# Layer 0's routing done batch by batch inside its attention, the last batch's beside the first expert weights; head steps respaced; layer 1's side work moved

## The chip, the cores and the metric

The kernel runs on one core of a Trainium2 chip. The core has a matrix engine (TensorE, PE in the profile), three engines for element-wise work (VectorE or DVE, ScalarE or ACT, GpSimd or POOL) and an engine that issues DMAs (SyncE or SP). Each has its own instruction stream, and they meet at semaphores. The metric is the device time of one launch in microseconds: 3414.86 us before the change, the median of three runs (3413.18 to 3416.5).

## The reference

Two layers of gated cross-attention and mixture of experts on x of shape (8, 512, 256), in float32:

```python
x = x + jnp.tanh(g_xattn[0]) * _L0_xattn_ref(ctx_1024, _layernorm(x), ...)
x = x + jnp.tanh(g_ffn[0]) * _L0_ffn_ref(_layernorm(x), Wg, w1, w2)
x = x + jnp.tanh(g_xattn[1]) * _L1_xattn_ref(_layernorm(x), ctx_1024, w_q, w_k, w_v, w_o)
x = x + jnp.tanh(g_ffn[1]) * _L1_ffn_ref(_layernorm(x), gate_w, gate_bias, w1, ..., sw3)

def _L0_ffn_ref(x, Wg, w1, w2):
    xr = x.reshape(-1, d)                        # S = 4096 tokens
    E = Wg.shape[1]                              # 16 experts
    C = (S + E - 1) // E                         # 256 places for each
    gate = jax.nn.softmax(xr @ Wg, axis=-1)
    idx = jnp.argmax(gate, axis=1)
    gates_s = jnp.take_along_axis(gate, idx[:, None], axis=1)[:, 0]
    onehot = jax.nn.one_hot(idx, E, dtype=jnp.int32)
    loc = jnp.sum((jnp.cumsum(onehot, axis=0) - 1) * onehot, axis=1)
    valid = loc < C
    loc_pad = jnp.minimum(loc, C)
    dispatched = jnp.zeros((E, C + 1, d)).at[idx, loc_pad].set(xr)[:, :C]
    h = jax.nn.relu(jnp.einsum('ecm,emf->ecf', dispatched, w1))
    expert_out = jnp.einsum('ecf,efm->ecm', h, w2)
    gathered = expert_out[idx, jnp.minimum(loc, C - 1)]
    return (gathered * (gates_s * valid)[:, None]).reshape(x.shape)
```

Layer 0's attention has 8 heads of 128 channels; its keys and values come from the 512 context rows and the 512 normalised rows of x. A token's place in its expert is the number of earlier tokens of all batches that chose the same expert, so the routing of a batch needs the counts of the batches ahead of it, and nothing of the batches behind it. Layer 1's attention has 16 heads of 16 channels.

## The kernel before, in words

Tokens lie on 128 partitions, so a batch has four tiles of 128 tokens (TB = 4) and the whole input 32 (NT). A product in full precision is three products of a high and a low part (`mm3`, L34 to L36): ACT rounds the high part out of PSUM, DVE or POOL subtracts it to get the low part. The program is a row of blocks, with all engines meeting between two of them: layer 0's attention, its routing, its experts, layer 1's attention, its gate, its experts.

Layer 0's attention (`layer0_attention`, L57) takes 8 batches of 8 heads. A step is one head; heads go in pairs, hp 0 to 3, with par 0 and 1, and (hp, par) names a step below. The function `plan` writes the order of a step's work as a string that all engines follow: `scores` (q times k for one tile of queries), `turn` (transposes of the probabilities), `qk` (q and k of the next head), `v` (values of the next pair, in even steps), `fin` (probabilities times values of the head before), `out` (its output projection), and in (3, 1) `pro` (the turned and scaled input of the next batch). Results of qk, v, fin, out and pro go to two PSUM banks `a_pj` in turn; PE may not start a use of a bank before DVE has read it out two uses earlier (semaphore `pj_out`). Beside these, DVE finds the row maxima, and it has per-batch work hung behind `scores1` or `turn0` of named steps: statistics of the next batch at (2, 0) and (2, 1), its normalisation at (3, 0), and `init_acc` at (0, 1). DVE adds the heads' outputs into `a_x_acc`, which SP stores to DRAM at the end of a batch.

The routing block (`layer0_route`) loads all of this back, normalises each batch (`normalise_and_score`: statistics on DVE L707 to L715, the power on POOL L789, z on DVE L850, transposes on PE L822, gate scores on PE L812), and then makes choice, place and row index for all 32 tiles at once with some 35 DVE instructions, each of which waits for the one before (L882 to L970). In `layer0_experts` POOL first issues 32 indirect DMAs that scatter z to its experts' rows (L1064); SP waits for all of them before it loads an expert's rows (L1037), and POOL splits weights (L1069) behind them in its queue. PE turns the rows (L1164), then multiplies, expert by expert.

Layer 1's attention takes 8 batches of 8 head pairs, 64 steps s = 0 to 7 of a batch b. Beside the scores and values of a pair, PE does side work for other batches in a `c_side` bank pair, in the order of a list of names, `TURN`; a use of a bank waits until the use two places ahead in that list has been read out (by DVE's low parts, L1603, or by `finish`, L1645). ACT makes the exponentials (L1519), DVE the row maxima four steps ahead (L1633), POOL the low parts of the probabilities (L1443).

The changed functions, with the line numbers of the profile:

## Time and profile before

| what | us |
|---|---|
| median of three runs | 3414.86 |
| the profiled execution | 3417.44 |
| its span, first to last instruction | 3415.2 |
| PE busy | 3002.8 (88%) |
| DVE busy | 2154.2 (63%) |
| ACT busy | 1771.0 (52%) |
| POOL busy | 1373.1 (40%) |
| layer 0's attention, eight batches | about 85 to 1660 |
| routing and scatters, to the first expert's rows | 1660 to 1783 |
| layer 0's experts | 1783 to 1989 |
| layer 1's attention | 2086 to 2750 |

Two slices lines of the page show the same: PE's busy share by fortieths of the span, and the clock that it was granted, in tenths of full speed. The dip at slices 20 and 21 is the routing.

```profile
PE   5999999999999999999729947999999976899995
PEclk8999999999999999999759967999999967999997
```

The profile is read by stages, since each has another limit: in the two attentions PE is busy nearly all the time and the question is what it waits for; in the stretch from 1660 to 1783 us it mostly idles at the lower of its two clock levels.

### The profile page before, as it was taken

To read this page: it belongs to the slowest core of one execution; us is meant where nothing else is said; L and a number is where in the kernel's file an instruction comes from. 1 tells how busy PE (TensorE), PEld (TensorE's weight loads), DVE (VectorE), ACT (ScalarE), POOL (GpSimd) and SP (SyncE) were. 2 spreads that over 40 slices of the span, in tenths; PEclk is the share of its full clock that TensorE was granted. 3 is DMA by queue.
4 is the path that set the end of the run, shared out by engine and by line. 5 is a ranking of instruction groups with operands and counts; after the bars stand their busy time and mean duration, and the time that the engine had idled before them with its cause. 6 is when DMAs were issued, how large, how long until landed. Compare 5 with 4: busy or idle time off the path is not lost. (4 is left out here: it accounts for less than half of the span.)

```text
span 3415.2 us, 48374 instructions
## 1 busy us (share of the span) xinstructions
PE 3002.8 (88%) x18092; PEld 2455.0 (72%) x18092; DVE 2154.2 (63%) x3635; ACT 1771.0 (52%) x2747; POOL 1373.1 (40%) x1016
## 2 busy tenths in 40 slices
PE   5999999999999999999729947999999976899995
PEld 4878878887887878888629943455555465899995
DVE  5676766767676666766625536777777546566665
ACT  3554545555555455555215515888888822355541
POOL 2111111111111111110144425777777724799986
PEclk8999999999999999999759967999999967999997
DMA  7201010000000001000135543333333114377754
GB/s 234 42 10 32 10 31 10 13 29 10 32 10 29 13 7 34 10 16 4 56 126 201 200 125 101 106 112 112 112 112 94 38 56 154 125 238 225 235 179 140
DMA packets 216245, 292.58 MB, mean 86 GB/s; under 512 B 19555, under 2 KB 158978, under 8 KB 216032
## 3 DMA queue, kind: packets, MB, share of 16 engines
q1 hardware_dynamic: 205536, 260.79, 24.0%
q0 software_dynamic: 10496, 28.92, 2.5%
q8 instruction: 137, 2.24, 0.3%
q14 instruction: 76, 0.62, 0.1%
HBM read 208.06 MB, written 81.53 MB: 85 GB/s over the span
## 5 line engine op out<-in xcount | busy, mean ns | idle before, releaser
L296 POOL TENSOR_TENSOR a_w_stage<-a_w_stage,a_consts 128x256 f32<-128x256 f32 x64 | 39.3, 614 | 1238.6 <-PE a_scores L36 1213.4
L1443 POOL TENSOR_TENSOR c_pT_lo<-c_prob,c_pT_hi 128x1024 fp32r<-128x1024 f32 x192 | 455.4, 2380 | 141.7 <-ACT c_pT_hi L1525 137.5
L378 ACT ACTIVATE a_prob<-a_scores,a_neg_max 128x1024 f32<-128x1024 f32 x256 | 286.0, 1117 | 345.8 <-DVE a_neg_max L471 345.8
L471 DVE TENSOR_REDUCE a_neg_max<-a_scores 128x1 f32<-128x1024 f32 x256 | 310.4, 1213 | 161.7 <-PE a_scores L36 161.6
L371 ACT ACTIVATE a_pT_hi<-a_probT 128x512 fp32r<-128x512 f32 x512 | 279.5, 599 | 188.8 <-PE a_probT L650 188.7
L1633 DVE TENSOR_REDUCE c_neg_max<-c_max 128x2 f32<-128x1024 f32 x248 | 302.5, 1220 | 78.0 <-PE c_max L1839 77.9
L422 DVE TENSOR_TENSOR a_pT_lo<-a_probT,a_pT_hi 128x512 fp32r<-128x512 f32 x512 | 327.9, 682 | 25.8 <-ACT a_pT_hi L371 24.3
L1519 ACT ACTIVATE c_prob<-c_scores 128x1024 f32<-128x1024 f32 x256 | 261.1, 1020 | 98.8 <-PE c_scores L1850 93.4
L650 PE MATMUL a_probT<-k_ident,a_prob 128*128 128x128 f32 x2048 | 269.3, 274 | 45.1 <-DVE a_pT_lo L422 45.1
L650 PEld LDWEIGHTS a_probT<-k_ident,a_prob 128*128 128x128 f32 x2048 | 234.3, 141 | 73.4 <-issue 49.9
L34 PE MATMUL m_h<-m_rT_hi,m_w_hi 128*128 128x256 f32 x880 | 255.5, 290 | 8.4 <-POOL m_w_lo L2214 8.2
L35 PE MATMUL m_h<-m_rT_lo,m_w_hi 128*128 128x256 f32 x880 | 250.4, 285 | 0.0
L36 PE MATMUL m_h<-m_rT_hi,m_w_lo 128*128 128x256 f32 x880 | 250.4, 285 | 0.0
L2214 POOL TENSOR_TENSOR m_w_lo<-m_w_in,m_w_hi 128x1024 fp32r<-128x1024 f32 x82 | 197.2, 2405 | 77.8 <-ACT m_w_hi L2255 76.5
L34 PE MATMUL a_pj<-a_pT_hi,a_v_hi 128*128 128x512 f32 x512 | 207.2, 405 | 14.7 <-DVE a_kvT_lo L422 12.8
L34 PE MATMUL a_scores<-a_kT_hi,a_qT_hi 128*128 128x512 f32 x512 | 208.0, 406 | 8.3 <-DVE a_kT_lo L423 7.6
L1525 ACT ACTIVATE c_pT_hi<-c_prob 128x1024 fp32r<-128x1024 f32 x192 | 203.4, 1060 | 13.8
L36 PE MATMUL a_pj<-a_pT_hi,a_v_lo 128*128 128x512 f32 x512 | 207.3, 405 | 0.0
L35 PE MATMUL a_pj<-a_pT_lo,a_v_hi 128*128 128x512 f32 x512 | 207.3, 405 | 0.0
L35 PE MATMUL a_scores<-a_kT_lo,a_qT_hi 128*128 128x512 f32 x512 | 201.2, 393 | 0.0
L36 PE MATMUL a_scores<-a_kT_hi,a_qT_lo 128*128 128x512 f32 x512 | 200.6, 392 | 0.0
L34 PEld LDWEIGHTS m_h<-m_rT_hi,m_w_hi 128*128 128x128 f32 x880 | 170.4, 194 | 9.5 <-DVE m_rT_lo L2320 8.6
(330 smaller groups left out, 8619.2 us busy)
## 6 DMA issues: line engine op xcount, KB each, us to landing
m_w_in<-L_ffn_w_in SPq DMA_DIRECT2D x117, 512.0 KB, 5.0
e_w_in<-L_ffn_w_in SPq DMA_DIRECT2D x32, 1024.0 KB, 6.8
qk_dram<-c_stage SPq DMA_DIRECT2D x64, 256.0 KB, 3.5
c_q_rows<-qk_dram SPq DMA_DIRECT2D x32, 512.0 KB, 4.6
c_k_rows<-qk_dram SPq DMA_DIRECT2D x32, 512.0 KB, 5.4
rows_in_dram<-a_zero SPq DMA_DIRECT2D x1, 10240.0 KB, 37.7
m_row_in<-rows_in_dram SPq DMA_DIRECT2D x39, 256.0 KB, 5.7
rows_out_dram<-m_res SPq DMA_DIRECT2D x39, 256.0 KB, 4.4
```

Source lines behind the costliest of these rows:

```text
L34: pe.matmul(out, l_hi, r_hi, start=start, stop=False)
L35: pe.matmul(out, l_hi, r_lo, start=False, stop=False)
L36: return pe.matmul(out, l_lo, r_hi, start=False, stop=stop)
L371: a(pT[0][:, 4 * half:4 * half + 4, qt * P:(qt + 1) * P], ps_t[:, half, :].rearrange("p (k q) -> p k q", k=4), ACT.Copy).then_inc(t_hi, 1)
L378: a(prob[:, qt, :], ps_s[:, qt % 2, :], ACT.Exp, bias=neg_max[:, qt:qt + 1], accum_out=row_sum[:, par, qt:qt + 1]).then_inc(exp_done, 1)
L422: return ve.tensor_tensor(out, ps, hi_ap.bitcast(F32), ALU.subtract)
L471: ve.tensor_reduce(neg_max[:, qt:qt + 1], ps_s[:, qt % 2, :], AX.X, ALU.max, negate=True).then_inc(max_done, 1)
L650: last = t.transpose(ps_t[:, half, k * P:(k + 1) * P], prob[:, qt, kt * P:(kt + 1) * P], ident[:])
L1443: g.tensor_tensor(flat(pT[1][:, kt - 1]), flat(prob[:, kt]), flat(pT[0][:, kt - 1]).bitcast(F32), ALU.subtract).then_inc(lo_pool, 1)
L1519: a(flat(prob[:, kt]), flat(ps_s[:]), ACT.Exp).then_inc(exp_done, 1)
L1525: a(flat(pT[0][:, kt - 1]), flat(prob[:, kt]), ACT.Copy).then_inc(hi_act, 1)
L1633: ve.tensor_reduce(two, max_bank(n, qt)[:], AX.X, ALU.max, negate=True).then_inc(max_done, 1)
```

## The change

Three things change in layer 0, and one in layer 1.

1. The routing is cut into functions that take one batch (`route_*`), and `layer0_route` is gone. The routing of batch b-1 runs inside batch b's attention. PE gets four new uses of the `a_pj` banks: `zt0` and `zt1` (the turned z) and `lg0` (the gate scores) in step (1, 1), `cn0` (the counts) in (2, 1). DVE measures and normalises at (0, 1), relates, numbers and chooses at (2, 0), adds up, numbers rows, locates and keeps at (3, 0). POOL does the power at hp 0 and four scatters at hp 3. `x_acc` is doubled and stays in SBUF, so nothing is loaded back; z is one batch long; oT is single. The gate weights are loaded with the constants at the start (13 loads for 12).
2. The last batch's routing stands at the start of the experts' block, beside the first weight loads: DVE does all of it ahead of its first weight split, POOL splits the first weights, then issues four scatters.
3. Odd steps order qk, turn and out otherwise, (3, 1) also its pro; `init_acc` goes to (0, 0), the statistics to (1, 0) and (1, 1), the normalisation of the next batch in pairs of tiles to (2, 1) and (3, 0).
4. In layer 1, PE's first y turn goes from the end of step 6 into step 7; the second y turn and the second ctx turn go behind a product of values; DVE's statistics go tile by tile over steps 3 to 5; ACT normalises two tiles and two tiles in step 6; DVE's `finish` goes ahead of the low part of the first y turn.

The diff, cut to its core:

```diff
+            elif hp == 1 and b:
+                steps = "scores0 turn3 qk0 zt0 scores1 fin0 scores2 fin1 zt1 turn0 scores3 lg0 qk1 turn1 qk2 out0 turn2 out1"
...
-                steps = steps.format("pro2 pro3", "pro0", "pro1 qk0 turn1 qk1 out0 turn2 qk2 out1")
+                steps = "scores0 turn3 pro2 scores1 pro3 fin0 scores2 fin1 pro0 turn0 scores3 pro1 turn1 qk0 qk1 qk2 out0 turn2 out1"
...
+                if hp == 0 and b:
+                    route_inverse_std(route, pool, b - 1)
...
+                if hp == 3 and b:
+                    if b == 1:
+                        pool.wait_ge(cleared, N_CLEARED)
+                    route_scatter(route, pool, b - 1)
...
-                    if (kind, j) == ("scores", 1):
-                        if ahead and hp == 2:
-                            statistics(b + 1, par)
-                        elif ahead and (hp, par) == (3, 0):
-                            normalise(b + 1, (4, 5, 6, 7))
-                        elif (hp, par) == (0, 1):
+
+                    at, after = (hp, par), (kind, j)
+                    if after == ("scores", 1):
+                        if at == (0, 0):
                             init_acc(b)
-                    elif (kind, j) == ("turn", 0):
-                        if ahead and (hp, par) == (2, 1):
+                        elif at == (0, 1) and b:
+                            route_measure(route, dve, b - 1)
+                        elif at == (1, 0) and ahead:
+                            statistics(b + 1, 0)
+                        elif at == (1, 1) and ahead:
                             statistics(b + 1, 2)
-                        elif ahead and (hp, par) == (3, 0):
-                            normalise(b + 1, (0, 1, 2, 3))
+                        elif at == (2, 0) and b:
+                            dve.wait_ge(pj_out, ROUTED[("lg", 0), b - 1])
+                            route_relate(route, dve, b - 1)
+                        elif at == (2, 1) and ahead:
+                            normalise(b + 1, (4, 5))
+                        elif at == (3, 0):
+                            if ahead:
+                                normalise(b + 1, (0, 1))
+                            if b:
+                                dve.wait_ge(pj_out, ROUTED[("cn", 0), b - 1])
+                                route_add_up(route, dve, b - 1)
+                    elif after == ("scores", 2):
+                        if at == (2, 0) and b:
+                            route_number(route, dve, b - 1)
+                        elif at == (3, 0) and b:
+                            route_number_rows(route, dve, b - 1)
+                    elif after == ("turn", 0):
+                        if at == (0, 1) and b:
+                            route_normalise(route, dve, b - 1)
+                        elif at == (1, 0) and ahead:
+                            statistics(b + 1, 1)
+                        elif at == (2, 0) and b:
+                            route_choose(route, dve, b - 1)
+                        elif at == (2, 1) and ahead:
+                            normalise(b + 1, (6, 7))
+                        elif at == (3, 0):
+                            if ahead:
+                                normalise(b + 1, (2, 3))
+                            if b:
+                                route_locate(route, dve, b - 1)
+                    elif after == ("turn", 1) and at == (3, 0) and b:
+                        route_keep(route, dve, b - 1)
...
+def route_measure(r, dve, b):
+    ve, x = r.nc.vector, r.x_acc[:, b % 2]
+    dve.wait_ge(r.step, route_done(r, "carry", b - 1))
+    for t in range(TB):
+        ve.bn_stats(r.stats[:, t, :], x[:, t, :]).then_inc(r.step, 1)
+    for t in range(TB):
+        dve.wait_ge(r.step, route_done(r, "bn0", b) + t)
...
+def route_normalise(r, dve, b):
+    x = r.x_acc[:, b % 2]
+    dve.wait_ge(r.rstd_ready, b + 1)
+    if b:
+        dve.wait_ge(r.scattered, 16 * TB * b)
+    for t in range(TB):
+        r.nc.vector.tensor_scalar(r.z[:, t, :], x[:, t, :], r.mv[:, t, 0:1], r.rstd[:, t:t + 1],
+                                     ALU.subtract, ALU.mult).then_inc(r.step, 1)
+def route_locate(r, dve, b):
+    ve, tiles = r.nc.vector, slice(TB * b, TB * b + TB)
+    dve.wait_ge(r.step, route_done(r, "place", b))
+    ve.tensor_reduce(r.loc[:], r.place[:], AX.X, ALU.add).then_inc(r.step, 1)
+    dve.wait_ge(r.step, route_done(r, "loc", b))
+    ve.tensor_scalar(r.valid[:], r.loc[:], float(C0), None, ALU.is_lt).then_inc(r.step, 1)
...
+def route_keep(r, dve, b):
+    ve, tiles = r.nc.vector, slice(TB * b, TB * b + TB)
+    dve.wait_ge(r.step, route_done(r, "row_i", b))
+    ve.tensor_scalar(r.loc[:], r.loc[:], float(C0 - 1), None, ALU.min).then_inc(r.step, 1)
+    dve.wait_ge(r.step, route_done(r, "kept", b))
+    ve.scalar_tensor_tensor(r.route_row[:, tiles], r.best[:], float(C0), r.loc[:], ALU.mult, ALU.add).then_inc(r.step, 1)
+    dve.wait_ge(r.exp_done, b + 1)
+    ve.tensor_reduce(r.total[:], r.ex[:], AX.X, ALU.add).then_inc(r.step, 1)
+    dve.wait_ge(r.step, route_done(r, "total", b))
...
+def route_scatter(r, pool, b):
+    pool.wait_ge(r.step, route_done(r, "row_i", b))
+    for t in range(TB):
+        at = bass.IndirectOffsetOnAxis(ap=r.row_i[:, TB * b + t:TB * b + t + 1], axis=0)
+        r.nc.gpsimd.indirect_dma_start(r.rows_d, at, r.z[:, t, :], None, bounds_check=E0 * C0 - 1, oob_is_err=False).then_inc(r.scattered, 16)
+def route_score(r, dst, zT):
+    for t in range(TB):
+        for c in range(DC):
+            last = r.nc.tensor.matmul(dst[:, t * E0:(t + 1) * E0], zT[:, c, t * P:(t + 1) * P], r.wg[:, c, :], start=c == 0, stop=c == DC - 1)
+    return last
...
-            for e in range(2):
-                load_w1(e, e)
+            load_w1(0, 0)
+            nc.sync.dma_start(x1v[:, B - 1], route.x_acc[:, (B - 1) % 2]).then_inc(x1_stored, 16)
+            load_w1(1, 1)
             for e in range(2):
                 load_w2(e, e)
-            sp.wait_ge(scattered, 16 * NT)
+            sp.wait_ge(route.scattered, 16 * NT)
...
+                if known(e, 0):
+                    route_scatter(route, pool, B - 1)
...
-            scatter(range(NT))
+            route_inverse_std(route, pool, B - 1)
...
             split_w1(0, 0, 0)
+            route_exponentials(route, act, B - 1)
             split_w1(1, 0, 1)
             split_w2(0, 0, 0)
...
+            route_measure(route, dve, b)
+            route_normalise(route, dve, b)
+            for c in range(DC):
+                dve.wait_ge(last_full, c + 1)
+                ve.tensor_copy(zT[:, c], ps_h[:, c]).then_inc(last_out, 1)
+            dve.wait_ge(last_full, 3)
+            ve.tensor_copy(flat(route.logits[:]), ps_h[:, 2, 0:TB * E0]).then_inc(last_out, 1)
...
+            route_locate(route, dve, b)
+            route_keep(route, dve, b)
             w2_low(0, 0)
...
+            for c in range(DC):
+                route_turn(route, pe, ps_h[:, c], c, B - 1).then_inc(last_full, 1)
+            pe.wait_ge(last_out, 2)
+            route_score(route, ps_h[:, 2], zT).then_inc(last_full, 1)
+            route_count(route, pe, ps_h[:, 3], B - 1).then_inc(last_full, 1)
             turn_rows(0, 0, 0)
...
-                      ("fin", 3, b), ("max", 0, b + 1), ("k", 0, b + 2), ("y", 0, b + 2), ("fin", 4, b), ("y", 1, b + 2), ("k", 1, b + 2)]
+                      ("fin", 3, b), ("max", 0, b + 1), ("k", 0, b + 2), ("fin", 4, b), ("y", 0, b + 2), ("y", 1, b + 2), ("k", 1, b + 2)]
...
-                    normalise(b + 2)
+                    normalise(b + 2, (0, 1))
...
+                if s == 6 and soon:
+                    normalise(b + 2, (2, 3))
...
-                if s == 5 and soon:
-                    measure(b + 2)
+                if s in (3, 4, 5) and soon:
+                    measure(b + 2, ((0, 1), (2,), (3,))[s - 3])
...
-                elif s == 5 and soon:
-                    turn("ctx", 1, b + 2)
                 elif s == 7 and soon:
-                    turn("y", 1, b + 2)
+                    turn("y", 0, b + 2)
 
                 scores(n, 1)
                 if ahead:
                     for_maximum(n + AHEAD, 1)
                 if n:
                     values(n - 1, 2)
+                if s == 5 and soon:
+                    turn("ctx", 1, b + 2)
+                elif s == 7 and soon:
+                    turn("y", 1, b + 2)
                 middle(0)
...
-                elif s == 6 and soon:
-                    turn("y", 0, b + 2)
```

How rows move, in the order of each engine's program. First POOL, between layer 0's attention and the experts' first weights, before; `rn_rstd` is the power, `rows_in_dram` the experts' rows, `e_w_lo` a weight's low part:

```order
L300 TENSOR_TENSOR a_wqk_lo<-a_w_stage,a_wqk_hi 128x512
L69 UNCONDITIONAL_BRANCH
L785 UNCONDITIONAL_BRANCH
L789 TENSOR_TENSOR rn_rstd<-rn_var,k_neg_half 128x4 x8
L748 UNCONDITIONAL_BRANCH
L1056 UNCONDITIONAL_BRANCH
L1064 DMA rows_in_dram<-z,row_i 4096x256 x32
L1069 TENSOR_TENSOR e_w_lo<-e_w_in,e_w_hi 128x2048 x2
L1018 UNCONDITIONAL_BRANCH
```

and after, from the scatters of the last but one batch on:

```order
L308 TENSOR_TENSOR a_wqk_lo<-a_w_stage,a_wqk_hi 128x512
L1112 DMA rows_in_dram<-z,r_row_i 4096x256 x4
L69 UNCONDITIONAL_BRANCH
L1230 UNCONDITIONAL_BRANCH
L1105 TENSOR_TENSOR r_rstd<-r_var,k_neg_half 128x4
L1238 TENSOR_TENSOR e_w_lo<-e_w_in,e_w_hi 128x2048
L1112 DMA rows_in_dram<-z,r_row_i 4096x256 x4
L1238 TENSOR_TENSOR e_w_lo<-e_w_in,e_w_hi 128x2048
L1188 UNCONDITIONAL_BRANCH
```

Of 32 scatters ahead of the first weight split, four are left here, behind it, and the power is that of one batch. Next DVE in step (3, 0), before, from the work behind `turn0` to the first x_acc; `a_y` is the next batch's normalisation, `a_neg_max` a tile's row maxima, `a_v_lo` the low part of values:

```order
L501 TENSOR_SCALAR a_y<-a_x_in,a_mv,a_rstd 128x256 x4
L471 TENSOR_REDUCE a_neg_max<-a_scores 128x1
L423 SCALAR_TENSOR_TENSOR a_kT_lo<-a_pj,a_qk_bias,a_kT_hi 128x512
L422 TENSOR_TENSOR a_v_lo<-a_pj,a_v_hi 128x512
L422 TENSOR_TENSOR a_pT_lo<-a_probT,a_pT_hi 128x4x128 x2
L422 TENSOR_TENSOR a_v_lo<-a_pj,a_v_hi 128x512 x2
L454 SCALAR_TENSOR_TENSOR a_x_acc<-a_pj,a_inv_sum,a_x_acc 128x256 x2
```

and after, from the row maxima on:

```order
L494 TENSOR_REDUCE a_neg_max<-a_scores 128x1
L438 SCALAR_TENSOR_TENSOR a_kT_lo<-a_pj,a_qk_bias,a_kT_hi 128x512
L437 TENSOR_TENSOR a_v_lo<-a_pj,a_v_hi 128x512
L437 TENSOR_TENSOR a_pT_lo<-a_probT,a_pT_hi 128x4x128 x2
L1090 TENSOR_SCALAR r_loc<-r_loc 128x4
L1092 SCALAR_TENSOR_TENSOR route_row<-r_best,r_loc 128x4
L1094 TENSOR_REDUCE r_total<-r_ex 128x4
L1096 RECIPROCAL r_gate<-r_total 128x4
L1098 SCALAR_TENSOR_TENSOR route_w<-r_gate,tg,r_valid 128x4
L1099 COPY r_sums<-r_sums 128x16
L437 TENSOR_TENSOR a_v_lo<-a_pj,a_v_hi 128x512 x2
L469 SCALAR_TENSOR_TENSOR x_acc<-a_pj,a_inv_sum,x_acc 128x256 x2
```

Between the probabilities' low parts of `turn1` and the second of the values' low parts, six small instructions came in, which are `route_keep`; the rows of the attention stand in the order they had. Ahead of the stretch shown, `a_y` has two tiles where it had four, and behind them stand the five instructions of `route_locate`. Last PE in layer 1, from the end of step 6 to the side product in step 7, before; `c_y` are the rows turned for the keys of a later batch, `c_o_raw` sums of values:

```order
L1768 MATMUL c_side<-k_ident,c_y 128x128 x4
L1850 MATMUL c_scores<-c_q_rows,c_k_rows 128x512 x2
L1839 MATMUL c_max<-c_k_rows,c_q_rows 128x512 x2
L1871 MATMUL c_values<-c_pT_hi,c_v_cols 66x512
L1871 MATMUL c_values<-c_pT_lo,c_v_cols 66x512
L1871 MATMUL c_values<-c_pT_hi,c_v_cols 66x512
L1871 MATMUL c_values<-c_pT_lo,c_v_cols 66x512
L1807 MATMUL c_side<-k_ident,c_o_raw 128x66 x4
L1768 MATMUL c_side<-k_ident,c_y 128x128 x4
L1850 MATMUL c_scores<-c_q_rows,c_k_rows 128x512 x2
```

and after:

```order
L2014 MATMUL c_side<-k_ident,c_o_raw 128x66 x4
L1975 MATMUL c_side<-k_ident,c_y 128x128 x4
L2057 MATMUL c_scores<-c_q_rows,c_k_rows 128x512 x2
L2046 MATMUL c_max<-c_k_rows,c_q_rows 128x512 x2
L2078 MATMUL c_values<-c_pT_hi,c_v_cols 66x512
L2078 MATMUL c_values<-c_pT_lo,c_v_cols 66x512
L2078 MATMUL c_values<-c_pT_hi,c_v_cols 66x512
L2078 MATMUL c_values<-c_pT_lo,c_v_cols 66x512
L1975 MATMUL c_side<-k_ident,c_y 128x128 x4
L34 MATMUL c_side<-c_cT_hi,c_wqk_hi 128x512
```

Both turns of `c_y` stand later: the first ahead of the second scores of step 7, the second behind the values that follow those.

## Rows read from the trace of the kernel before

**Rows 1.** The stage of the routing (busy time of each engine, then PEclk, DMA share, GB/s).

```profile
1660.00:1783.00 123.00, 44.41 (x196) 41.32 (x196) 45.88 (x154) 15.92 (x20) 46.59 (x41) 0.51 0.32 107
```

**Rows 2.** Timeline of the routing: start, us, engine, line, operation, [idle before, releaser].

```profile
1658.77 1.66 DVE L454 SCALAR_TENSOR_TENSOR a_x_acc<-a_pj,a_inv_sum,a_x_acc 128x256 f32<-128x256 f32 x4 [1.08 <-PE a_pj L36]
...
1668.14 0.89 DVE L707 BATCH_NORM_STATS2 rn_stats<-rn_x 128x6 f32<-128x256 f32 x2 [7.71 <-DMA rn_x<-x_dram]
...
1670.65 1.02 POOL L789 TENSOR_TENSOR rn_rstd<-rn_var,k_neg_half 128x4 f32<-128x4 f32 x1 [84.47 <-DVE rn_var L715]
...
1673.20 1.37 DVE L850 TENSOR_SCALAR z<-rn_x,rn_mv,rn_rstd 128x256 f32<-128x256 f32 x4
...
1674.72 1.94 PE L822 MATMUL rn_T<-k_ident,z 128*128 128x128 f32 x8 [15.28 <-DVE z L850]
...
1680.22 3.43 PE L812 MATMUL rn_logit<-rn_wg,rn_yT 128*128 128x16 f32 x16
...
1726.28 0.69 DVE L899 COPY r_sums_a<-r_in_tiles 128x512 f32<-128x512 f32 x1 [3.19 <-PE r_in_tiles L944]
...
1733.95 0.19 DVE L964 SCALAR_TENSOR_TENSOR r_row<-r_best,r_loc 128x32 f32<-128x32 f32 x1
...
1735.06 0.25 DVE L970 SCALAR_TENSOR_TENSOR route_w<-r_gate,tg,r_valid 128x32 f32<-128x32 f32 x1
```

**Rows 3.** Timeline from the routing's end to the first expert's rows.

```profile
1735.82 0.89 SPq L1031 DMA_DIRECT2D e_w_in<-L_ffn_w_in  x2
1736.71 1.23 POOL L1064 DMA_INDIRECT rows_in_dram<-z,row_i  x1 [34.08 <-issue]
...
1740.85 1.91 ACT L1087 ACTIVATE e_w_hi<-e_w_in 128x2048 fp32r<-128x2048 f32 x1 [21.05 <-DMA e_w_in<-L_ffn_w_in]
...
1750.59 2.29 DVE L1128 TENSOR_TENSOR e_w_lo<-e_w_in,e_w_hi 128x2048 fp32r<-128x2048 f32 x1 [15.28 <-ACT e_w_hi L1093]
...
1751.02 2.71 POOL L1064 DMA_INDIRECT rows_in_dram<-z,row_i  x1 [0.30 <-issue]
...
1778.30 0.97 POOL L1064 DMA_INDIRECT rows_in_dram<-z,row_i  x1 [0.30 <-issue]
1779.29 9.00 POOL L1069 TENSOR_TENSOR e_w_lo<-e_w_in,e_w_hi 128x2048 fp32r<-128x2048 f32 x2
...
1783.13 1.11 PE L1164 MATMUL e_t<-k_ident,e_rows 128*128 128x128 f32 x4 [57.31 <-DMA e_rows<-rows_in_dram]
```

**Rows 4.** What PE waited for in layer 0's attention: us in total, times, longest.

```profile
PE a_probT L650 <- DVE a_pT_lo L422: 45.1, 26, 2.6
PE a_pj L34 <- DVE a_kvT_lo L422: 23.5, 15, 2.5
PE a_scores L34 <- DVE a_kT_lo L423: 7.6, 8, 1.7
```

**Rows 5.** Timeline of PE in one batch: waits in steps (1, 1), (2, 1), (3, 1).

```profile
1150.61 1.16 PE L650 MATMUL a_probT<-k_ident,a_prob 128*128 128x128 f32 x8 [1.59 <-DVE a_pT_lo L422]
...
1199.87 1.16 PE L650 MATMUL a_probT<-k_ident,a_prob 128*128 128x128 f32 x8 [2.46 <-DVE a_pT_lo L422]
...
1234.82 0.50 PE L34 MATMUL a_pj<-a_pT_hi,a_v_hi 128*128 128x512 f32 x1 [1.82 <-DVE a_kvT_lo L422]
```

**Rows 6.** PE in fin0 and in fin1 of that step (busy, PEclk, DMA share, GB/s).

```profile
1234.82:1239.27 4.45, 4.45 (x13) 0.62 0.10 31
1240.65:1243.47 2.82, 2.82 (x14) 1.00 0.00 0
```

**Rows 7.** What PE waited for in layer 1's attention, 2150 to 2650 us.

```profile
PE c_side L1768 <- DVE c_yT_lo L1603: 12.4, 6, 2.1
PE c_max L1839 <- DVE c_neg_max L1633: 6.9, 5, 1.4
PE c_side L1768 <- DVE c_cT_lo L1603: 6.7, 5, 1.4
PE c_scores L1850 <- ACT c_prob L1519: 1.5, 6, 0.3
```

**Rows 8.** Steps 6 and 7 of one batch of layer 1 (columns as in group 1).

```profile
2315.76:2340.08 24.32, 20.62 (x98) 10.51 (x98) 17.09 (x24) 18.95 (x26) 15.59 (x10) 1.00 0.43 128
```

More of the change, by code:

```diff
@@ L190, in layer0_attention @@
                 KEYS_DONE[n + 1] = START[n] + uses.index(("qk", 2)) + 1
+            for use in (("zt", 1), ("lg", 0), ("cn", 0)):
+                if use in uses:
+                    ROUTED[use, n // 8 - 1] = START[n] + uses.index(use) + 1
             if n:
@@ L258, in batch @@
                     sp.wait_ge(pj_out, OUT_DONE[8 * b - 1])
-                    dma(at(x1v, b - 1), x_acc[:]).then_inc(stored, 16)
+                    dma(at(x1v, b - 1), x_acc[:, (b - 1) % 2]).then_inc(stored, 16)
                 last = known(b, B - 1)
@@ L348, in use_bank @@
                 src = pj[:, bank, :]
-                if kind == "out":
+                if not highs(use):
                     return
@@ L404, in step @@
                         late = None
+                    if b and (hp, par) == (2, 0) and (kind, j) == ("turn", 1):
+                        route_exponentials(route, act, b - 1)
             def pair(b, hp):
@@ L431, in use_bank @@
                     dve.wait_ge(hi_done, k + 1)
-                elif kind == "out":
+                else:
                     dve.wait_ge(pj_full, u + 1)
@@ L909, in places, with __init__ @@
     return b, a
-def layer0_route(nc, x1_dram, wg_d, K, tg, z, row_i, route_row, route_w):
-    with ExitStack() as ctx:
+ROUTE_ORDER = ("bn0", "bn1", "bn2", "bn3", "mv0", "mv1", "mv2", "mv3", "var", "z0", "z1", "z2", "z3", "peak", "rel", "first", "number",
+             "least", "best", "chosen", "sum1", "sum2", "sum3", "sum4", "before", "place", "loc", "valid", "row", "off", "row_i",
+             "kept", "route_row", "total", "gate", "route_w", "carry")
+class Route:
+    def __init__(self, nc, ctx, K, tg, z, x_acc, wg_d, rows_d, route_row, route_w):
         def sb(name, shape, dt=F32):
```

252 lines of the change are left out of this document (160 added, 92 removed).

## The prediction

> **What bounds the kernel now.** I read the busy times by stage first, since each stage has another limit. In the two attentions PE is the bound. Between them lies a stretch of 123 us in which PE is busy for 44.41 us, all at the lower of its two clock levels (granted 0.51), and no other engine for more than 46.59 us [rows 1]. A stretch in which no engine is half busy is a chain: one engine's small step, then the next one's. So the timeline of that stretch came second. It begins when DVE's last addition to x_acc ends, at 1658.77 + 1.66 = 1660.43, and ends when PE turns the first expert's rows, at 1783.13 [rows 2, 3]: 122.70 us. The reader is to see three pieces in it. Up to 1668.14 x is stored and loaded back; up to 1735.31 all 32 tiles are normalised, scored and placed; from 1736.71 to 1779.27 POOL issues 32 scatters, and PE's first rows wait for the last of them. Third came the waits of PE inside the two attentions: there a wait costs its length, because PE has nothing else to do. In layer 0 they are 45.1 + 23.5 + 7.6 = 76.2 us over eight batches, 9.5 a batch [rows 4]; in layer 1 12.4 + 6.9 + 6.7 + 1.5 = 27.5 us over some six [rows 7].
>
> **The routing.** What was one chain over 32 tiles becomes seven chains of four tiles hidden in the attention, and an eighth in the open. Of the eighth I add up the path, from 1660.43 on, to PE's first rows:
>
> - the meeting of the engines between two blocks: 1735.82 - 1735.31 = 0.5 [rows 2, 3];
> - statistics of four tiles, ahead of POOL's power: 1670.65 - 1668.14 = 2.5, of which two of the three small closing instructions go: 2.2; the power 1.02 and its hand-overs: 1.4 [rows 2];
> - z of four tiles 1.4; the eight transposes 1.94 and the rest of the two copies, which are like the 512-column copy of 0.69: 2.8 [rows 2];
> - the scores of four tiles 3.4, their copy and its hand-over 0.5 [rows 2];
> - seven small DVE instructions to the choice. They follow each other by (1735.06 - 1733.95) / 5 = 0.22 on 32 columns [rows 2], and here have 4 or 64: 1.5;
> - counts, two products of 64 columns, and the hand-overs: 1.0, an estimate from the scores' 0.21 a piece;
> - a copy and eleven small instructions up to the row index: 12 x 0.22 = 2.6, and 0.2 to POOL;
> - four scatters. 31 starts from 1736.71 to 1778.30, less the extra 1.73 of the long one, make 1.29 each [rows 3]: 5.1;
> - from the last scatter's end to PE's first rows 1783.13 - 1779.27 = 3.9 [rows 3].
>
> That is 26.5. One more thing belongs to it: of the 32 scatters one took 2.71 instead of 0.97, and it ran beside DVE's 2.29 us subtraction of a weight's low part [rows 3]. In the new order that same subtraction follows DVE's last six small instructions, 1.3 us behind the row index, and so falls into the four scatters: 1.7 more. 28.2 in all, and a gain of 122.7 - 28.2 = 94.5.
>
> The Trainium skill ("SBUF — State Buffer", section "Who interferes with whom") says that a DVE instruction with two SBUF inputs and a GpSimd instruction that reads SBUF exclude each other for the whole instruction, whichever began first. By that rule the long scatter is no accident and comes in every run; by the count alone, one in 32, four scatters would pay 0.2 on average, and the sum would be 1.5 us lower. The one long scatter in the trace began under that subtraction, as the rule has it.
>
> The bounds of this term: each of the four scatters long, 5.2 more, with a slower start of the block such as POOL's 1.4 instead of 0.5 [rows 3], makes 34; the scores at the full clock, hand-overs at nothing and no long scatter make 24. The weights are no part of the path: the first weight's high part began 5.0 after its load was issued [rows 3], and POOL's low part takes half of 9.00, so it ends some 12 us into the stage, ahead of the scatters at about 18 [rows 3]. The store of the last batch goes out between the first two weight loads and only SP's last wait needs it. The POOL queue matters here: before, two weight splits stood behind 32 scatters; now one stands ahead of four and one behind, which delays neither, as PE needs the second later than the first rows.
>
> **The attention of layer 0.** Each of seven batches takes in what left the chain. PE gets eight transposes, the scores and the counts; at the low level they took 1.94 + 3.43 [rows 2], so about 2.7 at the full one, and 0.2 for the counts. DVE gets 2.2 + 1.4 + 2 x 0.69 + some 25 small ones at 0.22: 10 us of a batch of (1660 - 85) / 8 = 197. That fits as a whole; the price lies in which step it falls, because each odd step already has a wait of 1.59 on DVE's low part of the probabilities [rows 5]. Step by step, estimates from these lengths:
>
> - (0, 1): `init_acc` goes, the measuring comes behind scores1 and z behind turn0 (1.4 in place of a wait of 1.59): -0.2.
> - (1, 0): the statistics of two tiles come behind turn0, two tiles being about half of the 2.2: +0.5, the rest lies in DVE's idle time.
> - (1, 1): 2.6 of PE work comes, and takes the place of the wait of 1.59: +1.0.
> - (2, 0): seven small ones, spread over three places: +0.1.
> - (2, 1): the wait of 2.46 [rows 5] is longer than the others by the statistics, which are gone; the qk products between the turns take more of it, the counts add 0.2: -1.5.
> - (3, 0): `route_locate` is 1.1 and `route_keep` 1.3. The second stands between the probabilities' low part and the values' low part; what is late behind it is the release of a bank for `out0`: +1.5.
> - (3, 1): the wait of 1.82 on the first turned input stays, as that bank is read out no earlier; -0.3 from the qk products behind.
>
> Sum +1.1 a batch, 6.6 for six. The last batch has routing and no next batch's work: +1.2. The first has no routing, and loses about half of its waits: -5.2. Together +2.6; the bounds are -30, if the respacing took two in three of the 45.1 us of rows 4 that hang on the probabilities' low part, and +24 of the second rival.
>
> **Layer 1.** In step 7 PE waits 2.1 for the low part of the first y turn, because the second turn uses the bank pair again so soon; now `fin` stands between them in the list, and the product of values. In step 5 the second ctx turn waits 1.4 for the first; it goes 1.6 later. Also in step 5 DVE's four-tile statistics hold up a row maximum by 1.4; they are now cut in three. ACT's four normalisations hold up a score by 0.3; they are cut in two. I take all of it, 27.5 [rows 7], since what replaces each wait is work that PE has to do anyway. What is late next is ACT: in steps 6 and 7 it is busy 18.95 where PE is busy 20.62 [rows 8], so it still fits, with 1.7 to spare. The bounds are -30 and -13, the first with a short gain ahead of the loop, the second in the first rival. The loop's own clock stays full there [rows 8].
>
> **The start.** One more small load: SP's issues take 0.89 for two [rows 3], so +0.5, as PE's first work waits for the loads behind it; if it hides, nothing.
>
> **Sum.** -94.5 + 2.6 - 27.5 + 0.5 = -118.9. The profiled execution took 3417.44 us, 2.2 more than its span, and that rest stays: 3298.5. It lay 2.6 above the median, so the forecast is 3296.
>
> **Rivals.**
>
> 1. Layer 1 gains half. For it: ACT has to follow PE in order, and with 18.95 of 20.62 [rows 8] a late `exp` comes back as a wait of PE for c_prob, which is in the list already [rows 7]. Against it: the ACT work is the same and only lies better. -13 instead of -27.5: 3310.
> 2. The attention pays in clock. After the wait of 1.82 in (3, 1) PE's granted clock falls to its lower level for part of what follows: fin0 takes 4.45 at 0.62 where fin1, of the same size, takes 2.82 at 1.00 [rows 6]. That is 1.6 us, in seven batches. Now (1, 1) has 16 thin products and (3, 0) a new wait; if both drop the clock as well, 2 x 1.63 x 7 = 23 us come on top: 3319. Against it: the waits of 1.59 and 2.46 of the other steps were mostly followed by full clock. The Trainium skill ("TensorE: Matmul & The Clock Gate", section "HAM oscillation — how this bites in real kernels") says that a loop whose every pass lets PE idle between products can start every pass at half rate. By that rule each added wait would cost twice; here one place in a batch does so, and the waits at the others do not.
> 3. The same clock the other way: the respaced (3, 1) has scores and pro3 in another order ahead of fin0, and the seven drops and one other like them, 8 x 1.63 = 13 us, go: 3283. Against it: the wait itself stays by the bank rule.
> 4. Slower than before. DVE runs in order, and seven of its routing pieces wait for PE or POOL. If one of them waits for a result that comes only a step later (z for POOL's power, which stands behind two weight splits in POOL's queue), DVE stands, and with it row maxima and low parts for a step. A step is 197 / 8 = 25 us; 7 x 25 = 175 on top makes 3471. It decides from a stall of 17 us a batch on (119 / 7). Against it: each piece stands a step or more behind what it needs, and POOL is idle most of the attention.
>
> **How the numbers follow.** The forecast, with 3286 to 3304 as its own range (the routing's path by 24 to 34, the rest as reckoned), has 0.5; rival 1 has 0.13, rival 2 0.2, rival 3 0.15, rival 4 0.02. The range of 8 in 10 takes in rivals 1 to 3: 3279 to 3319. A difference of 0.2%, 6.8 us, is what a measurement of this kernel can tell from none. Slower: 0.02, by rival 4; within 0.2%: 0.01, a lesser stall of that kind; faster: 0.97.
>
> **What would show it.** The changed profile should have no stretch without PE work but one of some 28 us between attention and experts, with four scatters at its end, one of them near 2.7 us. In the attention the waits of PE for DVE should stay near 76 us, with one at out0 of (3, 0) and fewer at (2, 1), and the clock should drop once a batch, at fin0 of (3, 1). In layer 1 the waits for c_yT_lo, c_cT_lo and c_neg_max should be gone. The prediction is wrong if the stretch is over 40 us, if the eight batches of the attention together are longer or shorter by over 20 us, or if layer 1 is shorter by less than 20 us.

## The result and the profile after

The changed kernel takes 3280.12 us (median of eight runs, 3278.66 to 3284.0) for 3414.19 us of the kernel before (eight runs): a ratio of 0.961, with an interval of 0.9599 to 0.962. The profiled execution took 3281.08 us, 136.4 us less than that of before. The two slices lines of its page, PE's busy share and its granted clock, answer to those of the kernel before:

```profile
PE   5999999999999999999969938999999857999995
PEclk8999999999999999999979958999999958999997
```

The dip at the routing is one slice wide. The stage between the last addition to x_acc and the first turned rows, by busy time of each engine (PE, PEld, DVE, ACT, POOL, then PEclk, DMA share, GB/s), answers to [rows 1]:

```profile
1655.57:1683.83 28.26, 6.68 (x28) 5.98 (x29) 12.40 (x43) 5.76 (x4) 14.50 (x7) 0.52 0.58 194
```

It was 122.70 us and is 28.26. Its steps, from the timeline (start, us, engine, line, operation, [idle before, releaser]), answer to [rows 2, 3]:

```profile
1655.90 1.40 DVE L1016 BATCH_NORM_STATS2 r_stats<-x_acc 128x6 f32<-128x256 f32 x4 [0.33 <-PEq L69]
...
1657.88 1.04 POOL L1105 TENSOR_TENSOR r_rstd<-r_var,k_neg_half 128x4 f32<-128x4 f32 x1 [37.56 <-DVE r_var L1021]
1658.95 1.38 DVE L1030 TENSOR_SCALAR z<-x_acc,r_mv,r_rstd 128x256 f32<-128x256 f32 x4 [1.16 <-POOL r_rstd L1105]
1660.39 1.97 PE L1125 MATMUL e_h<-k_ident,z 128*128 128x128 f32 x8 [5.80 <-DVE z L1030]
...
1663.14 3.60 PE L1132 MATMUL e_h<-r_wg,e_zT 128*128 128x16 f32 x16 [0.78 <-DVE e_zT L1326]
1663.65 4.51 POOL L1238 TENSOR_TENSOR e_w_lo<-e_w_in,e_w_hi 128x2048 fp32r<-128x2048 f32 x1 [4.73 <-ACT e_w_hi L1258]
...
1667.04 0.22 DVE L1036 TENSOR_REDUCE r_peak<-r_logits 128x4 f32<-128x64 f32 x1
1667.29 0.95 DVE L1038 TENSOR_TENSOR r_rel<-r_logits,r_peak 128x64 f32<-128x64 f32 x1
...
1672.99 0.16 DVE L1084 TENSOR_TENSOR r_row_i<-r_row,r_off 128x4 int32<-128x4 f32 x1
...
1673.97 1.03 POOL L1112 DMA_INDIRECT rows_in_dram<-z,r_row_i  x1 [5.81 <-DVE r_gate L1096]
...
1674.16 2.28 DVE L1300 TENSOR_TENSOR e_w_lo<-e_w_in,e_w_hi 128x2048 fp32r<-128x2048 f32 x1
1675.31 1.99 POOL L1112 DMA_INDIRECT rows_in_dram<-z,r_row_i  x1 [0.30 <-issue]
1677.60 0.97 POOL L1112 DMA_INDIRECT rows_in_dram<-z,r_row_i  x1 [0.30 <-issue]
1678.87 0.98 POOL L1112 DMA_INDIRECT rows_in_dram<-z,r_row_i  x1 [0.30 <-issue]
...
1683.83 1.11 PE L1355 MATMUL e_t<-k_ident,e_rows 128*128 128x128 f32 x4 [13.21 <-DMA e_rows<-rows_in_dram]
```

The reader is to see one chain through all engines, and two places in it that are longer than their neighbours: r_rel, 0.95 where instructions of that size take 0.22, and the second scatter.

What PE waited for in layer 0's attention (us in total, times, longest) answers to [rows 4]:

```profile
PE a_pj L34 <- DVE a_kvT_lo L437: 18.9, 15, 2.5
PE a_probT L713 <- DVE a_pT_lo L437: 12.1, 26, 0.8
PE a_pj L34 <- DVE a_v_lo L437: 9.4, 14, 1.2
PE a_pj L34 <- DVE a_qT_lo L438: 4.1, 7, 0.6
...
PE a_scores L34 <- DVE a_kT_lo L438: 1.7, 1, 1.7
```

and in layer 1's, over 500 us, to [rows 7]; its steps 6 and 7 to [rows 8]:

```profile
PE c_scores L2057 <- ACT c_prob L1715: 2.6, 8, 0.5
PE c_side L34 <- DVE c_o_q L1849: 1.1, 5, 0.2
PE c_max L2046 <- DVE c_neg_max L1831: 1.1, 3, 0.4
PE c_side L1975 <- ACT c_y L1707: 1.0, 6, 0.2
...
2203.32:2224.08 20.76, 20.33 (x98) 10.31 (x97) 14.84 (x20) 18.89 (x26) 15.65 (x10) 1.00 0.51 148
```

In layer 0 the 45.1 us on the probabilities' low part became 12.1; in layer 1 all three large waits are gone, and steps 6 and 7 take 20.76 for 24.32.

By stages, from the first scores, last additions and first turned rows in the two timelines:

| stage | before | after | difference | forecast |
|---|---|---|---|---|
| start, to the first scores | 54.26 | 53.05 | -1.2 | +0.5 |
| layer 0's attention, to the last addition | 1606.17 | 1602.52 | -3.7 | +2.6 |
| routing, to the first expert's rows | 122.70 | 28.26 | -94.4 | -94.5 |
| layer 0's experts, to the first turn of layer 1 | 211.08 | 210.83 | -0.3 | 0 |
| layer 1 ahead of its loop | 91.58 | 88.88 | -2.7 | 0 |
| layer 1's loop, first to last scores | 656.67 | 628.71 | -28.0 | -27.5 |
| to the first rows of layer 1's experts | 103.54 | 102.99 | -0.6 | 0 |
| the rest | 569.2 | 563.86 | -5.3 | 0 |

### The profile page after: what moved, and what is told of

It is laid out like the page before. It is cut to its first block and busy times, and to the rows that moved or that the text cites. A ratio compares the mean times of both kernels' runs of the same rounds, so it can differ in the third digit from the quotient of the medians.

```text
span 3279.1 us, 48562 instructions
## 1 busy us (share of the span) xinstructions
PE 2987.4 (91%) x18120; PEld 2433.8 (74%) x18120; DVE 2167.4 (66%) x3805; ACT 1764.2 (54%) x2738; POOL 1372.2 (42%) x1016
## 5 line engine op out<-in xcount | busy, mean ns | idle before, releaser
L713 PE MATMUL a_probT<-k_ident,a_prob 128*128 128x128 f32 x2048 | 268.6, 273 | 12.1 <-DVE a_pT_lo L437 12.1
L2478 ACT ACTIVATE m_act_h<-m_h 128x256 f32<-128x256 f32 x220 | 84.0, 382 | 184.2 <-PE m_h L36 184.1
## 6 DMA issues: line engine op xcount, KB each, us to landing
rows_in_dram<-a_zero SPq DMA_DIRECT2D x1, 10240.0 KB, 37.6
```

The source lines that it names most:

```text
L713: last = t.transpose(ps_t[:, half, k * P:(k + 1) * P], prob[:, qt, kt * P:(kt + 1) * P], ident[:])
```

## The experiments

Of a step of layer 0, the time from its first scores to those of the next is given below, in the order (0, 0), (0, 1), (1, 0) ... (3, 1). For the kernel before and after, and for the runs, the fourth of eight batches:

```
before           26.40  22.13  26.28  22.12  26.23  23.02  26.76  28.46
after            26.24  21.76  26.72  23.47  26.21  21.44  27.77  28.33
d_old_spacing    26.35  22.88  26.78  24.52  26.23  22.56  27.81  26.94
f_keep_late      26.22  21.73  26.75  23.45  26.23  21.42  26.85  28.90
g_one_pro        26.20  21.75  26.75  23.43  26.23  21.42  27.80  25.92
h_all_three      26.22  21.75  26.74  23.44  26.23  21.42  26.85  26.57
i_keep_next      26.24  21.74  26.24  23.43  26.27  21.42  26.80  25.89
```

**The parts alone.** Layer 1's function of the changed kernel in the kernel before, and the other way round.

> The kernel before with layer 1's attention alone as changed; routing and layer 0 as before. Theory 1, the parts do not touch each other: the loop of layer 1's attention takes 628.7 us for 656.7 (that is 28.0 less), the work ahead of the loop 2.7 less, nothing else moves: 3414 - 30.7 = 3383, within 3380 to 3387. Theory 2, part of layer 1's gain comes from what changed ahead of it (shared SBUF, queues that are empty earlier): less than 20 us, above 3394.

Measured: 3382.38 us for 3412.78 before (ratio 0.9908, 0.9891 to 0.9924). The loop took 629.28, the part ahead of it 88.99.

> The changed kernel with layer 1's attention as before. Theory 1: all of layer 0's gain stays, 94.4 us of the routing stage and 4.9 of the attention ahead of it, so 3280 + 30.7 = 3311, within 3307 to 3315, and the unchanged end of the program (from the first turned rows of layer 1's experts on) lies within 3 us of the kernel before. Theory 2: the 5.3 us that the end was shorter in the changed kernel's trace come with the routing change, and the end is shorter here too by 4 to 6.

Measured: 3313.72 us (0.9711, 0.9694 to 0.9727). The routing stage took 28.23, the loop 657.94, and PE waits in it for c_yT_lo, c_cT_lo and c_neg_max as before. Theory 1 holds in both: the parts add, 30.4 + 99.1 = 129.5 us of some 134, which the intervals of the two (over 5 us either way) allow. The end of the program, which nothing changed, took 566.37 here, 2.8 less than in the kernel before and so just within the 3 of theory 1, and 569.03 in the run above.

**The changed kernel again.**

> The changed kernel once more, for its profile. Theory 1, whether the clock falls at fin0 of step (3, 1) depends on when in the run the same wait of 1.8 us falls: two of the seven again without a drop, the same two or others, and steps without one take 26.8 us for 28.3. Theory 2, the two were an accident of that execution: none or all seven drop now. The end of the program: by chance alone it lies between 563.9 and 569.2 us.

Measured: 3280.39 us. Again two of seven steps (3, 1) were without a drop of the clock, and others than in the first profile: the second and fifth instead of the third and sixth; they took 26.79 for 28.33: theory 1. The end took 563.74. Over the profiles of all these kernels it lies between 563.6 and 569.2, and reaches 568.36 in e_split_late, whose layer 0 is the changed one. So much of the table's 5.3 us is the execution's own. Whether all of it is stays open: the two profiles with layer 0 as before have the two longest ends, 569.2 and 569.03, and the ten with the changed one a mean of 565.0.

**The old order of the odd steps.** Here the routing stays in the attention, and the odd steps have their order of before (one of the four lines that differ):

```diff
-                steps = "scores0 turn3 qk0 scores1 fin0 scores2 fin1 cn0 turn0 scores3 qk1 turn1 qk2 out0 turn2 out1"
+                steps = "scores0 turn3 qk0 qk1 scores1 fin0 scores2 fin1 cn0 turn0 scores3 qk2 turn1 out0 turn2 out1"
```

> The changed kernel with the heads' odd steps in the order of before (qk0 qk1 side by side, qk2 alone, pro2 and pro3 side by side), the routing's four bank uses kept in their places. Theory 1, the respacing pays for the routing: without it odd steps keep the wait of 1.6 us for the probabilities' low part beside the routing's work, about 1.1 us in each of three odd steps of eight batches (the first batch, which has no routing, showed 22.15 to 21.00), so 25 us slower than the changed kernel: 3300 to 3310. Theory 2, as the prediction reckoned: the routing's work fills the waits that are there and the respacing gives little: under 10 us, 3280 to 3290.

Measured: 3311.02 us (0.9701, 0.9684 to 0.9717), 31 us slower than the changed kernel and 1 beyond the range of theory 1. Its waits of PE in the attention:

```profile
PE a_probT L713 <- DVE a_pT_lo L437: 37.6, 26, 2.3
PE a_pj L34 <- DVE a_kvT_lo L437: 23.6, 15, 2.5
PE a_pj L34 <- DVE a_v_lo L437: 9.4, 14, 1.2
PE a_scores L34 <- DVE a_kT_lo L438: 7.6, 8, 1.7
```

Theory 1 holds. From the first scores (at 54.70 here) to the last addition to x_acc (at 1684.66) the attention takes 1629.97 us for 1602.52 of the changed kernel, 27.4 more, and the table of steps shows 1.1 us in each of the odd steps (0, 1), (1, 1), (2, 1). Against the kernel before, with 1606.17, it is the other way: without the respacing the routing, with the work of DVE that moved beside it, costs the attention 23.8 us. So the two are large and nearly cancel. In this run fin0 of (3, 1) has its wait and no drop of the clock in any of the seven batches. PE's wait at fin0, and the granted clock of the whole of it (busy, PEclk, DMA share, GB/s):

```profile
1046.41 0.50 PE L34 MATMUL a_pj<-a_pT_hi,a_v_hi 128*128 128x512 f32 x1 [1.83 <-DVE a_kvT_lo L437]
...
1046.41:1049.25 2.84, 2.84 (x12) 1.00 0.49 166
```

**Beside the scatters.** DVE's first subtraction of a weight's low part moved behind the low part of the first rows:

```diff
-            w2_low(0, 0)
             rows_lo(0, 0)
+            w2_low(0, 0)
```

> The changed kernel with DVE's first subtraction of a second weight's low part (2.28 us) moved behind the low part of the first rows, so that it no longer runs beside the last batch's four scatters. Theory 1, the long scatter (1.99 us for 0.97) comes from that subtraction: all four take 0.97 to 1.05, the stretch from the last addition to x_acc to the first turned rows is 27.2 us for 28.3, and the subtraction fits into the 3.6 us that DVE then has free. Theory 2, the second scatter is long for another reason (its place, the traffic of the weight loads): it stays near 2 us and the stretch at 28.3.

The four scatters in its timeline:

```profile
1674.91 1.03 POOL L1112 DMA_INDIRECT rows_in_dram<-z,r_row_i  x1 [5.81 <-DVE r_gate L1096]
1676.24 0.98 POOL L1112 DMA_INDIRECT rows_in_dram<-z,r_row_i  x1 [0.30 <-issue]
1677.53 0.98 POOL L1112 DMA_INDIRECT rows_in_dram<-z,r_row_i  x1 [0.30 <-issue]
1678.81 0.97 POOL L1112 DMA_INDIRECT rows_in_dram<-z,r_row_i  x1 [0.30 <-issue]
```

They take 0.97 to 1.03 and the stage 27.23: theory 1. The one time was 3285.59 us, 5.5 above the changed kernel's, of which 4.5 stand in the end of that execution (568.36); 1 us can be read only from the stage.

Then POOL's own first split, moved behind the scatters on top of that:

```diff
+                if known(e, 0):
+                    route_scatter(route, pool, B - 1)
                 pool.wait_ge(w1_hi, e + 1)
...
-                if known(e, 0):
-                    route_scatter(route, pool, B - 1)
```

> The version of e_split_late with POOL's first weight split (4.5 us) behind the last batch's four scatters instead of ahead of them. In the changed kernel DVE's subtraction of the peaks (r_rel, two SBUF inputs, 64 columns) takes 0.95 us where its neighbours of that size take 0.22, and ends as POOL's split ends. Theory 1, POOL's split holds DVE's subtraction up: r_rel takes 0.22 and the stretch to the first turned rows is 26.5 us for 27.2; the split then ends just as PE's first product needs it. Theory 2, r_rel is slow for another reason, such as the broadcast of its second input: 0.9 again, and the stretch 27.2.

r_rel in it, and DVE's own weight split, which now begins during the second of two of POOL's:

```profile
1666.33 0.22 DVE L1038 TENSOR_TENSOR r_rel<-r_logits,r_peak 128x64 f32<-128x64 f32 x1
...
1677.15 9.01 POOL L1240 TENSOR_TENSOR e_w_lo<-e_w_in,e_w_hi 128x2048 fp32r<-128x2048 f32 x2
...
1683.62 4.70 DVE L1300 TENSOR_TENSOR e_w_lo<-e_w_in,e_w_hi 128x2048 fp32r<-128x2048 f32 x1
```

The stage took 26.61, and r_rel 0.22: theory 1. DVE's split took 4.70 for 2.28; it ended at 1688.32, 2.16 after POOL's two had ended at 1686.16, which is about its own length. One run gave 3276.74 us.

**What is left in steps (3, 0) and (3, 1).** `route_keep` behind turn2 instead of turn1:

```diff
-                    elif after == ("turn", 1) and at == (3, 0) and b:
+                    elif after == ("turn", 2) and at == (3, 0) and b:
```

> The changed kernel with the six small instructions of route_keep moved in step (3, 0) from behind turn1 to behind turn2. Theory 1, the wait of PE for a_v_lo in that step (1.15 us, seven times) comes from them: it falls to 0.2, step (3, 0) takes 26.8 us for 27.8, and the whole 7 us less: 3273. Theory 2, what is late there is the work ahead (locate behind turn0): the wait stays and the time is 3280; or the six instructions now hold up the first row maximum of the next step, and the time is the same while the wait stands elsewhere.

Measured: 3281.09 us (0.9608, 0.9593 to 0.9623), no gain. The wait for a_v_lo is gone (2.6 us in all for 9.4) and (3, 0) takes 26.85, but fin0 of (3, 1) now waits 2.37 instead of 1.81, and the clock drops behind it in six of seven batches; (3, 1) takes 28.90. It is theory 2 in its second form: DVE's late six instructions reach the next step.

The order of (3, 1) with a free bank for fin0:

```diff
-                steps = "scores0 turn3 pro2 scores1 pro3 fin0 scores2 fin1 pro0 turn0 scores3 pro1 turn1 qk0 qk1 qk2 out0 turn2 out1"
+                steps = "scores0 turn3 pro2 scores1 fin0 scores2 fin1 pro3 turn0 pro0 scores3 pro1 turn1 qk0 qk1 qk2 out0 turn2 out1"
```

> The changed kernel with step (3, 1) in the order scores0 turn3 pro2 scores1 fin0 scores2 fin1 pro3 turn0 pro0 scores3 pro1 and the rest as it was, so that fin0 takes a bank that is free. Theory 1, the wait of 1.8 us at fin0 and the clock drop behind it both come from the bank: both go, step (3, 1) takes 25 to 26 us in all seven batches for 28.3 or 26.8, and the whole 12 to 20 us less: 3260 to 3268. Theory 2, the wait moves to a later use of the same banks (pro0 or pro1, which now follow each other): step (3, 1) stays at 26.5 to 28.5, and the time above 3272.

Measured: 3268.26 us (0.9571, 0.9556 to 0.9585). Step (3, 1) takes 25.92 in every batch, and the granted clock from 85 to 1640 us is full:

```profile
85.00:1640.00 1555.00, 1513.12 (x8693) 1286.77 (x8692) 1123.53 (x2034) 801.54 (x1412) 236.37 (x257) 1.00 0.08 21
```

Theory 1 by the steps; the gain of 11.9 us is just below the 12 that it named. Smaller waits of 0.85, 0.86 and 0.59 us stand in the later uses of the banks.

All three edits together:

> The three edits of the runs beside it together. Theory 1: their gains add, 1 + 7 + 12 to 20: 3252 to 3260. Theory 2: they share slack, since a batch without one wait runs into the next: less than 15 us, above 3265.

Measured: 3266.13 us (0.9561, 0.9548 to 0.9574), the time of theory 2. They do not add: `route_keep` behind turn2 gives 0.95 in (3, 0) and takes 0.65 in (3, 1). So it was moved once more:

```diff
                         elif at == (3, 0) and b:
                             route_number_rows(route, dve, b - 1)
+                        elif at == (3, 1) and b:
+                            route_keep(route, dve, b - 1)
+                        elif at == (1, 0) and ahead:
+                            statistics(b + 1, 1)
...
-                        elif at == (1, 0) and ahead:
-                            statistics(b + 1, 1)
...
-                    elif after == ("turn", 1) and at == (3, 0) and b:
-                        route_keep(route, dve, b - 1)
```

> The version of h_all_three with route_keep moved on into step (3, 1), behind scores2, and the second piece of the statistics in step (1, 0) from behind turn0 to behind scores2. In both places DVE then stood idle for 1.5 us and more. Theory 1, what is left of these pieces is only their place: (3, 0) stays at 26.8, (3, 1) goes back from 26.6 to 25.9 and (1, 0) from 26.7 to 26.2, so 7 x 1.2 = 8 us less than h_all_three: 3256 to 3260. Theory 2, DVE's order in these steps has no free place left, and the wait moves on once more: 3264 to 3268.

Measured: 3256.7 us (3255.32 to 3257.56; 0.9536, 0.9523 to 0.9549), faster than both kernels, 23 us less than the changed one. (1, 0), (3, 0) and (3, 1) take 26.24, 26.80 and 25.89: theory 1.

## Why the prediction was right, and where it missed

The forecast was 3296 in a range of 3279 to 3319; 3280.12 lies at its lower end. The direction and the two terms that carry it, 94.5 and 27.5, came out within half a microsecond. What missed is some 16 us: by the table 6.3 in the attention, its clock included, 2.7 ahead of layer 1's loop, 1.7 at the start and 5.3 at the end. That the time also lies near the 3283 of rival 3 is luck: three of the eight drops that it has are gone, some 5 us, and not all.

**The routing's path: right as a sum, wrong in pieces.** 28.26 for 28.2. The long scatter came, but took 1.99 and not 2.71: +1.0 for the +1.7 reckoned. The seven small instructions to the choice took from 1667.04 to 1669.51, 2.47 for 1.5; 0.73 of it came as POOL's weight split held r_rel up, which I had put at nothing ("delays neither"). From the row index's end at 1673.15 to the first scatter's start went 0.82 where I had 0.2. The row shown names r_gate as what ended POOL's wait, but in the last batch of the attention, with POOL idle and r_gate (at 1619.90) 4.5 us behind the scatter, the same 0.81 goes by:

```profile
1614.46 0.16 DVE L1084 TENSOR_TENSOR r_row_i<-r_row,r_off 128x4 int32<-128x4 f32 x1
...
1615.43 1.05 POOL L1112 DMA_INDIRECT rows_in_dram<-z,r_row_i  x1 [34.31 <-DVE r_row_i L1084]
```

So it belongs to the hand-over from index to scatter and not to this place; what it consists of stays open. Against these, the four scatters with the long one took 5.88 for 6.8, the meeting of the engines and the statistics 2.31 for 2.7, and the power with its hand-overs 1.07 for 1.4. Misses of +1.0 and +0.6 against -0.9, -0.4 and -0.3 lie behind the exact sum; that they cancel is luck.

The Trainium skill ("SBUF — State Buffer", section "Who interferes with whom") says that a DVE instruction with two SBUF inputs contends with a GpSimd instruction that reads SBUF, and that the order of issue decides which of the two waits. Both directions are in the rows above: DVE's 2.28 us stretched a scatter, and POOL's 4.51 us stretched a DVE instruction of 64 columns to 0.95 us, ending 0.08 behind it. The prediction drew only the first from the rule, and had it hold whichever began first. The rows do not bear that out for a scatter already under way. In both kernels one was running when DVE's subtraction began, here the first of the four (to 1675.00, with DVE's start at 1674.16), and before this one (to 1750.71, with DVE's start at 1750.59), ahead of the long one of [rows 3]:

```profile
1749.74 0.97 POOL L1064 DMA_INDIRECT rows_in_dram<-z,row_i  x1 [0.30 <-issue]
```

DVE's subtraction then took 2.28 and 2.29, as it did with POOL idle (2.28, e_split_late).

**The attention's steps: near in the sums, wrong in what fills the waits.** Against the forecast per step of -0.2, +0.5, +1.0, +0.1, -1.5, +1.5, -0.3, from (0, 1) on, the table gives -0.37, +0.44, +1.35, -0.02, -1.58, +1.01, -0.13. With -0.16 at (0, 0) the sum for such a batch is +0.5 for +1.1. Over the six middle batches it was 0.1 us instead of 6.6: half of that miss is the steps, and half the two batches that had no clock drop, 1.6 each. The first batch gave -4.6 for -5.2, the last +0.9 for +1.2.

The statement that PE's waits for DVE stay near 76 us failed: the three lines of [rows 4] fell to 12.1 + 18.9 + 1.7 = 32.7, with 9.4 and 4.1 on two others. The step that failed is that I let the routing's work take the place of the waits that were there, in one sum per step with the respacing. The run with the old order shows otherwise: 37.6 of the 45.1 us stay beside that work, which costs 23.8 us, and it is the respacing that takes 27.4 away. The lower bound of -30 that I gave the respacing was thus close to its value. That the sums per step came near is luck in so far as two large terms, both reckoned too small, cancel.

**The clock, rival 3 in part.** Of eight places with a drop in the kernel before, five are left. The one at (2, 1) of the first batch is gone with its wait of 2.46, but it is not in a_layer1_only either, which has the wait (that step takes 23.01 there for 24.31). And two of seven fin0 are without. I had the wait at fin0 right, 1.81 for 1.82, and the drop as certain behind it. It is not. Two fin0 of the same profile (start, us, ..., [idle before, releaser]; then busy, PEclk, DMA share, GB/s):

```profile
1028.34 0.50 PE L34 MATMUL a_pj<-a_pT_hi,a_v_hi 128*128 128x512 f32 x1 [1.81 <-DVE a_kvT_lo L437]
626.09 0.50 PE L34 MATMUL a_pj<-a_pT_hi,a_v_hi 128*128 128x512 f32 x1 [1.83 <-DVE a_kvT_lo L437]
...
1028.34:1032.80 4.46, 4.46 (x13) 0.62 0.42 148
626.09:628.93 2.84, 2.84 (x12) 1.00 0.50 171
```

The same wait, once with the lower clock level behind it and once without; with the old order none of seven dropped, and the drops went to step (0, 1) of three batches instead. The length of the wait alone does not decide it. Nor does it look like mere chance: in all five profiles with this order of (3, 1) and these waits (this one, b_routing_only, c_again, e_split_late, j_scatter_first) the batches without a drop lie three apart, the third and sixth or the second and fifth, but for the seventh in j_scatter_first, two behind the fifth. That speaks for the moment at which the wait falls; no run moves that moment alone, so it is not shown. Without the wait there is no drop at all (g_one_pro). The Trainium skill ("TensorE: Matmul & The Clock Gate", section "HAM oscillation — how this bites in real kernels"), by which a loop with an idle gap in each pass can start every pass cold, describes the kernel before, with seven of seven; here it held for five. Rival 2, drops at (1, 1) and (3, 0) as well, did not come.

**Layer 1.** -28.0 for -27.5 in the loop: steps 5, 6 and 7 take 10.29, 9.80 and 10.96 for 11.36, 12.24 and 12.08. Rival 1 did not come: the wait for c_prob rose from 1.5 to 2.6 us only, with ACT busy 18.89 of 20.76. Ahead of the loop 2.7 went which I had left out as "a short gain"; with layer 1's function of before this part took 91.58 and 89.94, in ten profiles of the new one 86.7 to 89.0, so it is 1 to 5.

**The start and the end** vary from one execution to the next: the first scores lay between 53.1 and 54.8 in the profiles with the added load, at 53.4 and 54.3 without it, and the profiled execution of the kernel before had the longest end of all. Its 2.6 us above the median of three were 3.2 above that of eight. A part of the change in them is not excluded: the two medians differ by 134.1 us, the stages of the table between start and end by 129.5. The forecast had nothing of it but the +0.5.

Rival 4, a routing piece that waits a whole step, is excluded by the steps: no step of any batch is more than 1.4 us longer than before, where such a piece would add some 17 in a batch.

## What to carry to other kernels

A serial stage between two busy ones is best worked out link by link, from rows of the same operation at its own size; here the sum held to a tenth of a microsecond, with some luck, as single links missed by up to one. Where a change adds work and moves work in the same steps, reckon the two apart: here each, +23.8 and -27.4 us, was over six times their sum, and it was the moving that made the adding free. A wait in a two-bank scheme is moved by the order of uses before it is moved by a faster engine: one use of a bank in another place (g_one_pro) gave 12 us.

## What the runs showed of the hardware beyond this

- POOL's 4.5 us subtraction held a DVE subtraction of 64 columns, both of whose inputs lie in SBUF, for 0.73 us (0.95 for 0.22), and DVE's 2.28 us one, begun during another of POOL's, went to 4.70 and ended 2.16 after it (j_scatter_first). The reduction just ahead of it, r_peak, took 0.22 beside the same instruction of POOL.
- A scatter that is held by DVE ends 0.86 us after DVE's instruction (1677.30 for 1676.44; before 1753.73 for 1752.88, [rows 3]), near the 0.97 of a whole scatter, as though it began only then; that it does is not shown. A scatter under way when the same instruction of DVE began held nothing up and was not held (1.03 beside 2.28, 0.97 beside 2.29).
- The lower clock level behind an idle stretch of 1.8 us is no property of the stretch alone: it came in seven of seven batches in the kernel before, in five of seven in the changed one, in a regular pattern, and in none of seven with the old order (d_old_spacing).
